# All K units of a cross-attention turned by VectorE and DMA in place of TensorE

## The chip, the cores and the metric

The kernel runs on one core of a Trainium2 chip. The metric is the device time of one execution in microseconds (us); lower is better. TensorE (PE in the profile, its weight loads PEld) multiplies, VectorE (DVE), ScalarE (ACT) and GpSimd (POOL) do the element work, SyncE (SP) issues nearly all DMAs.

## The reference, cut to what matters

The program is a two-layer Perceiver on 2 batches of 32 latent rows of 512 numbers, with a context of 2 x 512 rows. Layer 0 is a quantised mix with the context, a self attention and a mixture of experts. Layer 1 is a cross attention, a self attention and a low-rank feed-forward part. The change touches the cross attention's keys:

```
q = rmsnorm(x   @ Wq.T) as 32 heads of 128,  * q_norm_w
k = rmsnorm(ctx @ Wk.T) as  8 heads of 128,  * k_norm_w
v =         ctx @ Wv.T  as  8 heads of 128
scores = q @ k.T / sqrt(128) + mask
out = softmax(scores) @ v @ Wo.T
```

Keys and values hang on the context and the weights alone, so they can be computed at any time before the cross attention. The scores of a head need k with its 128 channels on the partitions, while the projection leaves context rows on the partitions: every k block has to be turned.

## The kernel before

**Units.** The K and V projections are cut into 32 units: 128 context rows times 512 output columns (4 heads), four quarters each, a quarter being three matmuls of 128x512 (the context and the weights are split into a high and a low part). Units 0 to 7 are V, 8 to 23 are the 16 K units, 24 to 31 are V again. A K unit's number among the K units is called v (or ki, k); v // 4 is its batch of four: (heads 0 to 3, context 0), (heads 0 to 3, context 1), (heads 4 to 7, context 0), (heads 4 to 7, context 1).

**The order on TensorE** is written out by hand. The chain of layer 0 and the first part of layer 1 stands in program order, and between its steps `fill(name)` issues the number of quarters that the table `FILL` gives for that place: `ln2` is the place of the second layer norm, `ffn1` to `ffn4` lie in the mixture of experts, `ln3` and `q0` around the query projection, `rest` takes what is left ahead of the scores, and `last` the final unit behind the first score. `WARM` gives numbers of matmuls without use; `first` stands at the very start, where the first weights are still on their way.

**A K unit's path.** When a unit's last quarter is done, ACT copies the bank to `kn` (three buffers, L1130) and squares it head by head with row sums (L1138); POOL takes mean + eps to the power -1/2 (L1333, L1337); one unit later DVE multiplies the four heads (L776). Then TensorE turns the unit with four transposes into bank 2 (L381, in the second quarter of the unit three later) and ACT copies the result to `kT` (L1121). On each engine all of that stands in one queue with the chain of the layers: the calls `evac(name)` on ACT, DVE and POOL stand where `fill(name)` stands on TensorE.

**Scores.** The loop over k = 0 to 15 (8 head groups x 2 contexts) is pipelined: score matmul k (L657), transposes of the probabilities of k - 2 (L667), products with V of k - 3 (L676). DVE adds the mask and takes the row minimum (L1019), ACT takes exponents (L1286), DVE divides (L1027), ACT copies the turned probabilities (L1295). After u = 5, 9 and 13 two output projections follow (L633), which read weight items 26 to 31; the last two groups' weights are `last_w`.

**Loads.** SP issues them in one queue, in program order: weight items into a ring of slots, each waiting until the slot's item before has been used (`load_item`); then the mask, into `kn`, once the last K unit has been turned; then, once all 32 units are done (`kv_unit_done`), `last_w`, the weights of the second self attention (`l1w`), `late`, `ag`, and item 31.

Of the kernel before, what the change touches and what calls it, by code (L numbers as in the profile page):

```python
# [60 lines left out]
FILL = [("start", 4), ("start2", 4), ("start3", 6), ("quant", 4), ("quant2", 10), ("mix", 7), ("mix2", 1), ("ln1", 1), ("heads", 3), ("soft1", 6), ("pv1", 3),  # L61
        ("ln2", 9), ("ln2b", 1), ("route", 0), ("ffn1", 2), ("ffn2", 0), ("ffn3", 3), ("ffn4", 2), ("ln3", 5), ("ln3b", 1), ("q0", 5), ("rest", 47), ("last", 4)]


WARM = [("first", 33), ("norm4", 5), ("turn4", 3), ("soft2", 9), ("pv2", 1), ("lo", 3), ("move", 2), ("norm5", 5), ("turn5", 3), ("rank", 2)]
# [3 lines left out]
K_FIRST = TILES  # L69
FILL_TO = {}  # L70
# [22 lines left out]
kv_unit_done kraw_ready kms_ready kms_eps rk_ready kn_ready kT_psum kT_ready v_ready  # L93
# [7 lines left out]
def build(nc, x_d, cst_d, fb_d, rw_d, ctx_d, kv_d, items_d, mask_d, late_d, ag_d, l1w_d, out_d):  # L101
    with ExitStack() as ctx:
# [24 lines left out]
        nmask = kn[:, 2, :]  # L127
# [13 lines left out]
        raw |= {("w", p): kraw[:, SLOT * p:SLOT * p + SLOT] for p in range(3)}  # L141
# [7 lines left out]
        DVE_SPLIT_AFTER = {14: (14, 15), 18: (16,), 21: (17,)}  # L149
# [8 lines left out]
        o7 = o5 + SLOT + L_N  # L158
        last_w = [lw[:, o:o + WIDE].rearrange("p (a n) -> p a n", n=HALF) for o in (o7, o4)]
# [70 lines left out]

        def slot(i):
            return ring[:, HOME[i], :] if HOME[i] < SLOTS else vraw[:, 0:SLOT]
# [8 lines left out]

        def turned(n):

            return key_of(n // 4 - 3) if n % 4 == 1 else None
# [31 lines left out]
        def _(sp):  # L276
# [9 lines left out]
            def load_raw(i):  # L286
                if i in ACT_LOADS:
                    return
                key, lo, n = PIECES[i]
                if key == ("w", 2):  # L290
                    wait_low(sp, 11)
                if key == ("w", 3):
                    sp.wait_ge(s["q2_ready"], B)
                sp.dma_start(raw[key][:, lo:lo + n], kv_d[key[1] + 2 * (key[0] == "w")][:, lo:lo + n])\
                  .then_inc(s[f"raw_in{i}"], 16)

# [26 lines left out]
            for i in range(9, ITEMS - 8 + SLOTS):  # L323
                load_item(i)
            sp.wait_ge(s["kT_psum"], KUNITS)
            for g in range(4):
                sp.dma_start(nmask[S * g:S * g + S, :], mask_d).then_inc(s["mask_in"], 16)
            sp.wait_ge(s["kv_unit_done"], UNITS)
            for i in range(2):
                sp.dma_start(last_w[i][:, :, 0:256], items_d[ITEMS - 2 + i].rearrange("p (a n) -> p a n", n=256))\  # L330
                  .then_inc(s[f"last_in{i}"], 16)
            for i in range(3):
                sp.dma_start(lastw[:, i, :], l1w_d[i]).then_inc(s[f"l1w_in{i}"], 16)
# [13 lines left out]
        def _(pe):  # L347
            def fill(name):

                n0, n1 = FILL_TO[name]
                for n in range(n0, n1):
                    u, kc = quarter(n)
                    part, tile = u // TILES, u % TILES
                    b, c = tile // 4, tile % 4
                    before = unit_before(u)
                    if kc == 0 and before is not None:
                        if key_of(before) is not None:
                            pe.wait_ge(s["kraw_ready"], key_of(before) + 1)  # L360
# [12 lines left out]
                    if kc == KC - 1:  # L373
                        mm.then_inc(s["kv_unit_done"], 1)
                    ki = turned(n)
                    if ki is not None:
                        pe.wait_ge(s["kn_ready"], ki + 1)
                        if ki >= 1:
                            pe.wait_ge(s["kT_ready"], ki)
                        for j in range(4):  # L380
                            mm = pe.transpose(ps[:, 2, P * j:P * j + P], kn[:, ki % 3, P * j:P * j + P], ident)  # L381
                        mm.then_inc(s["kT_psum"], 1)
# [46 lines left out]
            warm("first", 7, kn[:, 0, 0:256].bitcast(BF16), 140)  # L429
# [193 lines left out]
            pe.wait_ge(s["kT_ready"], KUNITS)  # L623
# [26 lines left out]
            for k in range(NU + 3):  # L650
                if k < NU:
                    g, b = k // B, k % B
                    if k >= 3:
                        pe.wait_ge(s["pmax_ready"], k - 2)
                    elif k:
                        pe.wait_ge(s["v_ready"], KUNITS - 2 + k)
                    pe.matmul(bank(SBANKS[k % 3]), qTx[:, g, b, :], kT[:, g, b, :],  # L657
# [101 lines left out]
        def _(dve):  # L759
# [8 lines left out]
            def evac(name):  # L768

                for u in ended(*FILL_TO[name]):  # L770
                    v = key_of(u - 1)
                    if v is not None:
# [4 lines left out]
                        ins.then_inc(s["kn_ready"], 1)  # L777
                    for i in DVE_SPLIT_AFTER.get(u, ()):
                        split(i)

            def split(i):
# [4 lines left out]
                dve.tensor_tensor(low[:, lo:lo + n], raw[key][:, lo:lo + n], hi[:, lo:lo + n].bitcast(F32),  # L786
                                  ALU.subtract).then_inc(s["low_done"], 1)
# [178 lines left out]
            inner(0)  # L966
            evac("ffn1")
# [34 lines left out]
            link(dve.tensor_scalar(nmask, nmask, -1.0, None, ALU.mult))  # L1002

# [108 lines left out]
        def _(act):  # L1112
            def evac(name):
                n0, n1 = FILL_TO[name]
                for n in range(n0, n1):
                    u, kc = quarter(n)
                    ki = turned(n)
                    if ki is not None:
                        act.wait_ge(s["kT_psum"], ki + 1)
                        g, b, c = 4 * (ki // TILES), ki % TILES // 4, ki % 4  # L1120
                        act.activation(kT[:, g:g + 4, b, P * c:P * c + P],  # L1121
                                       bank(2).rearrange("p (g n) -> p g n", g=4), ACT.Copy).then_inc(s["kT_ready"], 1)
# [25 lines left out]
            def split(i):  # L1148
# [5 lines left out]
                act.activation(hi_lo[key][0][:, lo:lo + n], raw[key][:, lo:lo + n], ACT.Copy)\  # L1154
# [302 lines left out]
```

## Time and profile before

| | us |
|---|---|
| median of 3 runs (240.08 to 240.15) | 240.08 |
| the profiled execution | 240.33 |
| its span, from the first to the last instruction | 238.40 |
| PE busy | 230.3 |
| ACT, DVE, POOL busy | 114.7, 112.6, 29.6 |

The profiled execution took 1.93 us more than its span and 0.25 us more than the median of the runs. PE is a matmul engine whose records overlap (a matmul's drain lies under the next one), so a stretch of PE is read by the chain of work that ended last, where pieces stand end to end.

### The profile page before, as it was taken

To read this page: it belongs to the slowest core of one execution; us is meant where nothing else is said; L and a number is where in the kernel's file an instruction comes from. 1 tells how busy PE (TensorE), PEld (TensorE's weight loads), DVE (VectorE), ACT (ScalarE), POOL (GpSimd) and SP (SyncE) were. 2 spreads that over 40 slices of the span, in tenths; PEclk is the share of its full clock that TensorE was granted. 3 is DMA by queue.
4 is the path that set the end of the run, shared out by engine and by line. 5 is a ranking of instruction groups with operands and counts; after the bars stand their busy time and mean duration, and the time that the engine had idled before them with its cause. 6 is when DMAs were issued, how large, how long until landed. Compare 5 with 4: busy or idle time off the path is not lost.

```text
span 238.4 us, 4424 instructions
## 1 busy us (share of the span) xinstructions
PE 230.3 (97%) x1725; PEld 156.2 (66%) x1725; DVE 112.6 (47%) x331; ACT 114.7 (48%) x320; POOL 29.6 (12%) x49
## 2 busy tenths in 40 slices
PE   6999999999999999999999999999999999999993
PEld 5878767778545565633577888875776767755551
DVE  1889816535497410624351420016652626066862
ACT  4579243755742341534488853236575666401210
POOL 1000011234202020331324320000000000000000
PEclk9999999999999999999999999999999999999998
DMA  6999988908799999979940001006999000023000
GB/s 211 371 402 419 418 357 294 410 10 293 301 352 382 425 430 419 422 246 419 411 199 0 0 4 44 0 0 208 397 420 377 14 0 0 3 51 129 5 3 22
DMA packets 12357, 52.86 MB, mean 222 GB/s; under 512 B 1264, under 2 KB 4720, under 8 KB 7344
## 3 DMA queue, kind: packets, MB, share of 16 engines
q1 hardware_dynamic: 11824, 51.72, 56.2%
q10 hardware_dynamic: 512, 0.85, 1.0%
q8 instruction: 14, 0.23, 0.4%
q14 instruction: 7, 0.06, 0.1%
HBM read 52.44 MB, written 0.13 MB: 221 GB/s over the span
## 4 chain that ended last, share of the span: by engine, by line
PE 89%; DVE 3%; ACT 3%; DMA 2%; issue 2%; DVEq 0%; ACTq 0%
PE ps L372 35%; PE ps L676 6%; PE ps L612 6%; PE ps L524 6%; PE ps L657 6%; PE ps L633 5%; PE ps L424 4%; PE ps L574 3%; PE ps L667 3%; PE ps L381 3%; PE ps L401 2%; DMA kT<-in_kv 2%; PE ps L646 2%; PE ps L733 1%; PE ps L476 1%
## 5 line engine op out<-in xcount | busy, mean ns | idle before, releaser
L372 PE MATMUL ps<-wsp,cts 128*128 128x512 f32 x372 | 93.3, 400 | 0.0
L372 PEld LDWEIGHTS ps<-wsp,cts 128*128 128x128 f32 x372 | 67.7, 188 | 16.4 <-issue 2.1
L1019 DVE CUSTOM_DVE_ANT_0 r<-ps,kn 128x512 f32<-128x512 f32 x16 | 11.1, 691 | 29.2 <-PE ps L657 29.2
L776 DVE TENSOR_SCALAR kn<-kn,sc 128x128 f32<-128x128 f32 x64 | 13.9, 279 | 13.8 <-POOL sc L1337 13.7
L1286 ACT ACTIVATE r<-r,sc 128x512 f32<-128x512 f32 x16 | 11.6, 724 | 16.1 <-DVE sc L1019 16.1
L1138 ACT ACTIVATE ksq<-kn 128x128 f32<-128x128 f32 x64 | 19.0, 298 | 0.5
L1143 ACT ACTIVATE V<-ps 128x512 f32<-128x512 f32 x16 | 9.3, 595 | 16.8 <-PE ps L372 16.8
L676 PE MATMUL ps<-r,V 128*128 128x128 f32 x128 | 17.0, 277 | 0.1
L1337 POOL TENSOR_TENSOR sc<-sc 128x4 f32<-128x4 f32 x16 | 16.6, 1039 | 1.3
L657 PE MATMUL ps<-kT,r 128*128 128x512 f32 x32 | 16.5, 602 | 0.0
L676 PEld LDWEIGHTS ps<-r,V 128*128 128x128 f32 x128 | 15.5, 192 | 0.5 <-ACT r L1295 0.5
L1130 ACT ACTIVATE kn<-ps 128x512 f32<-128x512 f32 x16 | 9.5, 595 | 10.5 <-PE ps L372 10.5
L667 PEld LDWEIGHTS ps<-cst,r 128*128 128x128 f32 x64 | 7.8, 141 | 8.8 <-issue 4.6
L1121 ACT ACTIVATE kT<-ps 128x512 f32<-128x512 f32 x16 | 9.4, 589 | 7.0 <-PE ps L381 7.0
L612 PE MATMUL ps<-ring,xT 128*64 128x512 f32 x56 | 12.7, 598 | 0.0
L1363 POOL TENSOR_TENSOR sc<-sc 128x1 f32<-128x1 f32 x2 | 1.1, 554 | 89.5 <-DVE sc L818 89.5
L1138 ACT ACTIVATION_READ_ACCUMULATOR ksq<-kn 128x1 f32 x64 | 12.0, 187 | 0.0
L1333 POOL TENSOR_SCALAR sc<-sc 128x4 f32<-128x4 f32 x16 | 4.2, 265 | 60.1 <-ACT ksq L1138 59.2
L524 PE MATMUL ps<-ring,xT 128*64 128x512 f32 x48 | 11.1, 595 | 0.0
L633 PE MATMUL ps<-ring,lastw 128*64 128x256 f32 x96 | 11.0, 382 | 0.0
L381 PE MATMUL ps<-cst,kn 128*128 128x128 f32 x64 | 9.6, 272 | 0.7 <-ACT kT L1121 0.7
L1295 ACT ACTIVATE r<-ps 128x512 f32<-128x512 f32 x16 | 9.3, 579 | 2.2 <-PE ps L667 2.1
(231 smaller groups left out, 303.2 us busy)
## 6 DMA issues: line engine op xcount, KB each, us to landing
ring<-in_items SPq DMA_DIRECT2D x28, 1024.0 KB, 8.0
lastw<-in_l1w SPq DMA_DIRECT2D x5, 1024.0 KB, 12.0
V<-in_items SPq DMA_DIRECT2D x4, 1024.0 KB, 8.8
kT<-in_kv SPq DMA_DIRECT2D x9, 256.0 KB, 7.1
V<-in_ctx SPq DMA_DIRECT2D x2, 1024.0 KB, 9.9
kT<-in_kv SPq DMA_DIRECT2D x4, 512.0 KB, 9.9
lastw<-in_items SPq DMA_DIRECT2D x2, 1024.0 KB, 7.6
r<-in_fb SPq DMA_DIRECT2D x1, 1408.0 KB, 5.8
```

The source lines that it names most:

```text
L372: mm = pe.matmul(unit_bank(u), a, w, start=(kc == 0 and q == 0), stop=(kc == KC - 1 and q == 2))
L381: mm = pe.transpose(ps[:, 2, P * j:P * j + P], kn[:, ki % 3, P * j:P * j + P], ident)
L524: mm = pe.matmul(ps[T * h:T * h + T, n, :], xT[:, 2 * a + k, :], w[:, k, h, :], start=(a == 0 and k == 0), stop=(a == 1 and k == 1))
L612: mm = pe.matmul(ps[T * h:T * h + T, (3, 4, 6, 7)[m], :], xT[:, 2 * a + k, :], w[:, k, h, :], start=(a == 0 and k == 0), stop=(a == 1 and ...
L633: mm = pe.matmul(halves(7)[h], otx[:, GH * g + j, :], w[:, j, 256 * h:256 * h + 256], start=(g == 0 and j == 0), stop=(g == KVH - 3 and j ...
L657: pe.matmul(bank(SBANKS[k % 3]), qTx[:, g, b, :], kT[:, g, b, :], start=True, stop=True).then_inc(s["sx_done"], 1)
L667: mm = pe.transpose(ps[:, (2, 5)[u % 2], P * j:P * j + P], pb[u % 3][:, P * j:P * j + P], ident)
L676: mm = pe.matmul(ps[:, 3 + u % 2, 0:P], V[:, g // 4, 4 * b + j, HD * (g % 4):HD * (g % 4) + HD], ptb[u % 2][:, P * j:P * j + P], start=(j ...
L776: ins = dve.tensor_scalar(cols, cols, rk[v % 2][:, g:g + 1], None, ALU.mult)
L1138: ins = act.activation(ksq[:, head], kn[:, k % 3, head], ACT.Square, scale=float(HD ** -0.5), accum_out=kms[k % 2][:, g:g + 1])
L1286: act.activation(pb[u % 3], pb[u % 3], ACT.Exp, bias=pmx[:, u:u + 1], scale=-1.0, accum_out=psm[:, u:u + 1]).then_inc(s["pexp_done"], 1)
L1337: pool.tensor_tensor(rk[k % 2], kms[k % 2], nhalf, ALU.pow).then_inc(s["rk_ready"], 1)
```

## The change

- TensorE's transposes of K units and ACT's copies to `kT` go. Right after its four multiplications DVE turns the unit in blocks of 32x32 with one instruction of 128x512. It writes with a step of 4 elements, so that the four units of a batch interleave in one block of 4 heads x 512 columns.
- A batch's block is parked: batch 0 where batch 1 goes, batch 1 where batch 2 goes, batch 2 where batch 3 goes, batch 3 in slot 0 of the ring. Four calls of `move_keys`, each with 16 DMAs of 32 partitions x 4 heads x 128 columns (64 KB), carry the 32-row blocks to the right partitions. Each call waits until its batch is turned and the move before it has landed. The scores of k = 0, 1, 8 and 9 wait for moves 0, 1, 2 and 3.
- The columns of the scores now stand in another order (column 4t + c of the bank is context row 128c + t). DVE reads the scores with a step of 4 elements and writes them in the old order.
- The mask goes to `xnw`, the place of the normalised rows, and is loaded earlier. Weight items 29 and 30 are loaded behind move 3 instead of ahead of the mask.
- `FILL`: four quarters go from `rest` to `soft1` (+1), `ln2` (+2) and `ln3` (+1). `WARM`: `first` is 101 matmuls of 44 columns instead of 33 of 140.
- The raw weights of K's second half are read to another part of `kT`; DVE's two splits of them come two instructions earlier, ahead of a K unit.

```diff
-FILL = [... ("soft1", 6), ("pv1", 3),
-        ("ln2", 9), ("ln2b", 1), ... ("ln3", 5), ("ln3b", 1), ("q0", 5), ("rest", 47), ("last", 4)]
+FILL = [... ("soft1", 7), ("pv1", 3),
+        ("ln2", 11), ("ln2b", 1), ... ("ln3", 6), ("ln3b", 1), ("q0", 5), ("rest", 43), ("last", 4)]
-WARM = [("first", 33), ...
+WARM = [("first", 101), ...
+MOVES = 16
...
-        nmask = kn[:, 2, :]
+        nmask = xnw[:, :]
...
+        k_blocks = (kT[:, 0:4, 1, :], kT[:, 4:8, 0, :], kT[:, 4:8, 1, :], ring[:, 0, :].rearrange("p (g n) -> p g n", g=4))
...
+            def move_keys(m):
+
+                sp.wait_ge(s["k_turned"], 4 * m + 4)
+                if m:
+                    sp.wait_ge(s[f"k_in{m - 1}"], 16 * MOVES)
+                g, b = 4 * (m // 2), m % 2
+                for i in range(4):
+                    src = k_blocks[m][S * i:S * i + S].rearrange("p g (j n) -> p j g n", j=4)
+                    for j in range(4):
+                        sp.dma_start(kT[S * j:S * j + S, g:g + 4, b, P * i:P * i + P], src[:, j])\
+                          .then_inc(s[f"k_in{m}"], 16)
...
-            for i in range(9, ITEMS - 8 + SLOTS):
+            for i in range(9, I_XO + 3):
                 load_item(i)
-            sp.wait_ge(s["kT_psum"], KUNITS)
+            sp.wait_ge(s["xT_ready"], 3)
             for g in range(4):
                 sp.dma_start(nmask[S * g:S * g + S, :], mask_d).then_inc(s["mask_in"], 16)
+            for m in range(3):
+                move_keys(m)
             sp.wait_ge(s["kv_unit_done"], UNITS)
...
+            move_keys(3)
+            sp.wait_ge(s["k_in3"], 16 * MOVES)
+            for i in range(I_XO + 3, ITEMS - 8 + SLOTS):
+                load_item(i)
...
-                    ki = turned(n)
-                    if ki is not None:
-                        pe.wait_ge(s["kn_ready"], ki + 1)
-                        if ki >= 1:
-                            pe.wait_ge(s["kT_ready"], ki)
-                        for j in range(4):
-                            mm = pe.transpose(ps[:, 2, P * j:P * j + P], kn[:, ki % 3, P * j:P * j + P], ident)
-                        mm.then_inc(s["kT_psum"], 1)
...
-            warm("first", 7, kn[:, 0, 0:256].bitcast(BF16), 140)
+            warm("first", 7, kn[:, 0, 0:256].bitcast(BF16), 44)
...
+                    if g % 4 == 0:
+                        pe.wait_ge(s[f"k_in{2 * (g // 4) + b}"], 16 * MOVES)
                     pe.matmul(bank(SBANKS[k % 3]), qTx[:, g, b, :], kT[:, g, b, :],
...
+                        dve.wait_ge(s["kn_ready"], v + 1)
+                        if v == 12:
+                            dve.wait_ge(s["item_used"], I_XO - 1)
+                        dve.transpose(k_blocks[v // 4].rearrange("p g (j r c) -> p c g j r", c=4, r=S)[:, v % 4],
+                                      kn[:, v % 3, :].rearrange("p (g j r) -> p g j r", j=4, r=S))\
+                           .then_inc(s["k_turned"], 1)
...
-                    dve.tensor_tensor_reduce(pb[u % 3], bank(SBANKS[u % 3]), nmask, 1.0, 3.0e38, ALU.add, ALU.min,
-                                             pmx[:, u:u + 1]).then_inc(s["pmax_ready"], 1)
+                    dve.tensor_tensor_reduce(rows_of[u % 3], bank(SBANKS[u % 3]).rearrange("p (n c) -> p c n", c=4), rows_of[3],
+                                             1.0, 3.0e38, ALU.add, ALU.min, pmx[:, u:u + 1]).then_inc(s["pmax_ready"], 1)
...
-                    ki = turned(n)
-                    if ki is not None:
-                        act.wait_ge(s["kT_psum"], ki + 1)
-                        g, b, c = 4 * (ki // TILES), ki % TILES // 4, ki % 4
-                        act.activation(kT[:, g:g + 4, b, P * c:P * c + P],
-                                       bank(2).rearrange("p (g n) -> p g n", g=4), ACT.Copy).then_inc(s["kT_ready"], 1)
...
                         if k >= 3:
-                            act.wait_ge(s["kT_psum"], k - 2)
+                            act.wait_ge(s["k_turned"], k - 2)
```

On TensorE, from the output projection of layer 0's attention (L424, L440 after the change) to the router's product (L512, L528): the quarters of `ln2`, the transposes of the normalised rows (L410, L426) and the quarter of `ln2b`. Before:

```order
L424 MATMUL ps<-ring,r 64x256 x8
L372 MATMUL ps<-wsp,cts 128x512 x3
L381 MATMUL ps<-cst,kn 128x128 x4
L372 MATMUL ps<-wsp,cts 128x512 x12
L381 MATMUL ps<-cst,kn 128x128 x4
L372 MATMUL ps<-wsp,cts 128x512 x12
L381 MATMUL ps<-cst,kn 128x128 x4
L410 MATMUL ps<-cst,xnw 128x64 x4
L372 MATMUL ps<-wsp,cts 128x512 x3
L512 MATMUL ps<-rw_t,xT 64x16 x8
```

After:

```order
L440 MATMUL ps<-ring,r 64x256 x8
L396 MATMUL ps<-wsp,cts 128x512 x33
L426 MATMUL ps<-cst,xnw 128x64 x4
L396 MATMUL ps<-wsp,cts 128x512 x3
L528 MATMUL ps<-rw_t,xT 64x16 x8
```

Three groups of four transposes have gone from this place, and two quarters (six matmuls) more stand in their stead.

On ACT at the same place, behind the unit that `pv1` ends: the K units whose last quarter lies in `ln2` (copy and squares), the copy of the turned rows `xT` (L1159, L1179), and the router's exponent. Before:

```order
L1130 ACTIVATE kn<-ps 128x512
L1138 ACTIVATE ksq,sc<-kn 128x128 x4
L1121 ACTIVATE kT<-ps 128x4x128
L1130 ACTIVATE kn<-ps 128x512
L1138 ACTIVATE ksq,sc<-kn 128x128 x4
L1121 ACTIVATE kT<-ps 128x4x128
L1159 ACTIVATE xT<-ps 128x256
L1215 ACTIVATE sc<-sc 128x16
```

After:

```order
L1150 ACTIVATE kn<-ps 128x512
L1158 ACTIVATE ksq,sc<-kn 128x128 x4
L1150 ACTIVATE kn<-ps 128x512
L1158 ACTIVATE ksq,sc<-kn 128x128 x4
L1150 ACTIVATE kn<-ps 128x512
L1158 ACTIVATE ksq,sc<-kn 128x128 x4
L1179 ACTIVATE xT<-ps 128x256
L1235 ACTIVATE sc<-sc 128x16
```

A third K unit has moved ahead of the copy of `xT`, and the copies to `kT` have gone.

On SP, from the last run of ring items to the weights of the second self attention. Before:

```order
L284 DMA ring<-in_items 128x2048 x7
L327 DMA kn<-in_mask 32x512 x4
L330 DMA lastw<-in_items 128x8x256 x2
L333 DMA lastw<-in_l1w 128x2048 x3
L334 DMA lastw<-in_late 128x1792
```

After:

```order
L290 DMA ring<-in_items 128x2048 x5
L345 DMA xnw<-in_mask 32x512 x4
L312 DMA kT<-kT 32x4x128 x48
L350 DMA lastw<-in_items 128x8x256 x2
L312 DMA kT<-ring 32x4x128 x16
L290 DMA ring<-in_items 128x2048 x2
L357 DMA lastw<-in_l1w 128x2048 x3
```

The 64 moves stand in the queue, 48 of them ahead of `last_w` and 16 behind, and two ring items stand behind all of them.

## Rows read from the trace of the kernel before

**Rows 1.** The page: busy time of the engines; the chain that ended last.

```profile
PE 230.3 (97%) x1725; PEld 156.2 (66%) x1725; DVE 112.6 (47%) x331; ACT 114.7 (48%) x320; POOL 29.6 (12%) x49
PE 89%; DVE 3%; ACT 3%; DMA 2%; issue 2%; DVEq 0%; ACTq 0%
```

**Rows 2.** The chain in order of time, K units: start, us taken, what, instructions.

```profile
62.55 0.57 PE ps L512 x16
...
125.63 0.63 PE ps L381 x4
126.26 2.76 PE ps L372 x12
129.02 0.43 PE ps L381 x4
...
145.40 12.27 PE ps L372 x54
```

**Rows 3.** Groups by shape: busy us, mean ns of one, idle before and its releaser.

```profile
L381 PE MATMUL ps<-cst,kn 128*128 128x128 f32 x64 | 9.6, 272 | 0.7 <-ACT kT L1121 0.7
...
L1048 DVE STREAM_TRANSPOSE r<-r 128x512 f32<-128x512 f32 x2 | 2.1, 1058 | 0.1
...
L900 DVE STREAM_TRANSPOSE r<-r 128x512 f32<-128x512 f32 x1 | 0.7, 711 | 0.0
```

**Rows 4.** The timeline of ACT in ln2: start, us, engine, line, operation.

```profile
59.49 0.60 ACT L1130 ACTIVATE kn<-ps 128x512 f32<-128x512 f32 x1 [0.78 <-PE ps L372]
...
61.31 0.58 ACT L1121 ACTIVATE kT<-ps 128x512 f32<-128x512 f32 x1
61.79 0.38 ACT L1159 ACTIVATE xT<-ps 128x256 f32<-128x256 f32 x1
```

**Rows 5.** The timeline of DVE and PE in the mixture of experts.

```profile
70.79 2.35 DVE L786 TENSOR_TENSOR wsp<-kT,wsp 128x1024 fp32r<-128x1024 f32 x2
...
73.78 1.12 DVE L959 SCALAR_TENSOR_TENSOR r<-r,sc,ps 128x128 f32<-128x128 f32 x4
...
76.90 0.66 PE L552 MATMUL ps<-cst,r 128*128 128x128 f32 x4
```

**Rows 6.** The timeline of the loop over scores.

```profile
163.55 0.66 PE L667 MATMUL ps<-cst,r 128*128 128x128 f32 x4 [0.44 <-DVE r L1027]
...
169.73 0.69 DVE L1019 CUSTOM_DVE_ANT_0 r<-ps,kn 128x512 f32<-128x512 f32 x1 [0.69 <-PE ps L657]
...
171.19 0.57 ACT L1295 ACTIVATE r<-ps 128x512 f32<-128x512 f32 x1
```

**Rows 7.** The chain in order of time, in the loop over scores.

```profile
172.32 0.89 PE ps L676 x8
...
181.20 1.05 PE ps L657 x2
...
200.60 0.19 ACT r L1286
```

**Rows 8.** The timeline of SP's queue: start and us of the issues.

```profile
110.22 0.33 SPq L284 DMA_DIRECT2D ring<-in_items  x1
...
145.43 1.73 SPq L327 DMA_DIRECT2D kn<-in_mask  x4
...
161.33 1.31 SPq L330 DMA_DIRECT2D lastw<-in_items  x2
```

**Rows 9.** DMA issues: KB each, median us from issue to landing.

```profile
kn<-in_mask SPq DMA_DIRECT2D x4, 64.0 KB, 1.8
...
lastw<-in_items SPq DMA_DIRECT2D x2, 1024.0 KB, 7.6
```

**Rows 10.** The timeline of PE at the start.

```profile
1.18 3.59 PE L401 MATMUL ps<-kn 128*128 128x140 bf16 x33 [1.18 <-DVE kn L833]
6.01 1.20 PE L390 MATMUL ps<-wsp,cts 128*128 128x512 f32 x4 [1.24 <-ACT wsp L1154]
15.75 0.29 PE L440 MATMUL ps<-r 64*128 64x64 bf16 x4
```

More of the change, by code:

```diff
@@ L57 @@
 ITEMS = 34
-FILL = [("start", 4), ("start2", 4), ("start3", 6), ("quant", 4), ("quant2", 10), ("mix", 7), ("mix2", 1), ("ln1", 1), ("heads", 3), ("soft1", 6), ("pv1", 3),
-        ("ln2", 9), ("ln2b", 1), ("route", 0), ("ffn1", 2), ("ffn2", 0), ("ffn3", 3), ("ffn4", 2), ("ln3", 5), ("ln3b", 1), ("q0", 5), ("rest", 47), ("last", 4)]
-WARM = [("first", 33), ("norm4", 5), ("turn4", 3), ("soft2", 9), ("pv2", 1), ("lo", 3), ("move", 2), ("norm5", 5), ("turn5", 3), ("rank", 2)]
+FILL = [("start", 4), ("start2", 4), ("start3", 6), ("quant", 4), ("quant2", 10), ("mix", 7), ("mix2", 1), ("ln1", 1), ("heads", 3), ("soft1", 7), ("pv1", 3),
+        ("ln2", 11), ("ln2b", 1), ("route", 0), ("ffn1", 2), ("ffn2", 0), ("ffn3", 3), ("ffn4", 2), ("ln3", 6), ("ln3b", 1), ("q0", 5), ("rest", 43), ("last", 4)]
+WARM = [("first", 101), ("norm4", 5), ("turn4", 3), ("soft2", 9), ("pv2", 1), ("lo", 3), ("move", 2), ("norm5", 5), ("turn5", 3), ("rank", 2)]
 UNITS, TILES = 32, 8
@@ L92 @@
 qsq_done qms_ready rq_ready qn_ready qnT_psum qTx_ready
-kv_unit_done kraw_ready kms_ready kms_eps rk_ready kn_ready kT_psum kT_ready v_ready
+kv_unit_done kraw_ready kms_ready kms_eps rk_ready kn_ready k_turned k_in0 k_in1 k_in2 k_in3 v_ready
 sx_done pmax_ready pexp_done pn_ready ptx_psum ptx_ready ox_done otx_ready
@@ L140, in build @@
         raw = {("c", b): kraw[:, SLOT * (2 + b):SLOT * (3 + b)] for b in range(B)}
-        raw |= {("w", p): kraw[:, SLOT * p:SLOT * p + SLOT] for p in range(3)}
+        raw |= {("w", p): kraw[:, SLOT * p:SLOT * p + SLOT] for p in range(2)}
         raw["w", 3] = vraw[:, SLOT:2 * SLOT]
@@ L148, in build @@
         ACT_SPLIT_AFTER = {4: (13,), 18: (16,), 21: (17,)}
-        DVE_SPLIT_AFTER = {14: (14, 15), 18: (16,), 21: (17,)}
+        DVE_SPLIT_AFTER = {18: (16,), 21: (17,)}
         lw = lastw.rearrange("p a n -> p (a n)")
@@ L229, in halves, with raw_of, like_raw @@
             return [ps[T * h:T * h + T, n, lo:lo + w] for h in range(2)]
+        def raw_of(key, lo, n):
+            return kT[:, 4 + lo // 512:4 + (lo + n) // 512, 1, :] if key == ("w", 2) else raw[key][:, lo:lo + n]
+        def like_raw(key, v):
+            return v.rearrange("p (a n) -> p a n", n=512) if key == ("w", 2) else v
         def slot(i):
@@ L240, in value_of @@
             return None if key_of(u) is not None else u if u < K_FIRST else u - KUNITS
-        def turned(n):
-            return key_of(n // 4 - 3) if n % 4 == 1 else None
         def quarter(n):
@@ L293, in load_raw @@
                     sp.wait_ge(s["q2_ready"], B)
-                sp.dma_start(raw[key][:, lo:lo + n], kv_d[key[1] + 2 * (key[0] == "w")][:, lo:lo + n])\
+                sp.dma_start(raw_of(key, lo, n), like_raw(key, kv_d[key[1] + 2 * (key[0] == "w")][:, lo:lo + n]))\
                   .then_inc(s[f"raw_in{i}"], 16)
+            def move_keys(m):
[8 more added lines that the diff above has]
+                          .then_inc(s[f"k_in{m}"], 16)
             for i in range(8):
@@ L622, in _ @@
             NU = KVH * B
-            pe.wait_ge(s["kT_ready"], KUNITS)
             pe.wait_ge(s["qTx_ready"], 8)
@@ L785, in split @@
                 hi, low = hi_lo[key]
-                dve.tensor_tensor(low[:, lo:lo + n], raw[key][:, lo:lo + n], hi[:, lo:lo + n].bitcast(F32),
-                                  ALU.subtract).then_inc(s["low_done"], 1)
+                dve.tensor_tensor(like_raw(key, low[:, lo:lo + n]), raw_of(key, lo, n),
+                                  like_raw(key, hi[:, lo:lo + n].bitcast(F32)), ALU.subtract).then_inc(s["low_done"], 1)
             def normalise(n):
@@ L966, in _ @@
             inner(0)
+            split(14)
+            split(15)
             evac("ffn1")
@@ L1002, in _ @@
             link(dve.tensor_scalar(nmask, nmask, -1.0, None, ALU.mult))
+            rows_of = [v.rearrange("p (c n) -> p c n", c=4) for v in (*pb, nmask)]
             dve.wait_ge(s["qnT_psum"], 4)
@@ L1153, in split @@
                     act.wait_ge(s["kv_unit_done"], TILES * (key[1] - 1))
-                act.activation(hi_lo[key][0][:, lo:lo + n], raw[key][:, lo:lo + n], ACT.Copy)\
+                act.activation(like_raw(key, hi_lo[key][0][:, lo:lo + n]), raw_of(key, lo, n), ACT.Copy)\
                    .then_inc(s["high_done"], 1)
```

## The prediction

> **What bounds the kernel now.** I read the page first. PE is busy 97% of the span and holds 89% of the chain that ended last; DVE and ACT are busy under half of it [rows 1]. So time is won where an instruction leaves TensorE's queue, or a wait of TensorE ends earlier; time on DVE, ACT or in a DMA costs only what it makes TensorE wait. The chain in order of time shows how K units look from there: twelve matmuls of a unit take 2.76 us, then four transposes 0.43 to 0.44 us, over and over; where no transposes stand between them, 54 matmuls take 12.27 us, 0.227 each, so 2.73 for twelve and 0.68 for a quarter [rows 2]. The groups by shape show the one wait that belongs to the transposes: 0.7 us before L381, ended by ACT's copy to `kT` [rows 3]. The four behind that wait take 0.63 us [rows 2].
>
> **What TensorE loses and gains.** All 64 transposes go: 16 times 0.44 = 7.0 us. The matmuls behind them come closer: 16 times (2.76 - 2.73) = 0.5, of which I take 0.4, since some units lie between other work already. The wait on ACT goes, 0.7, and with it the 0.2 by which the four behind it are long; ACT no longer has a copy to `kT`, so nothing takes that place. Quarters that only change their place cost the same 0.68 at the new one. In sum -8.3 us.
>
> **The moved quarters: a new wait in `ln2`.** ACT's queue now holds a third K unit ahead of the copy of `xT`. Before, the second unit's copy began at 59.49, ACT was free for the next copy at 61.31, 1.82 us later, and `xT` was copied from 61.79 to 62.17 [rows 4]; the router's product, which needs it, began at 62.55 [rows 2]. After, `ln2` begins 0.24 later (a quarter more and a group of transposes less in `soft1`). The second unit ends two groups of transposes (0.88) and one quarter (0.68) sooner within it, as that quarter now lies in `pv1`: 59.49 + 0.24 - 0.88 - 0.68 = 58.17. The third ends 2.73 later, at 60.90; ACT is free at 62.72, and `xT` is there at 63.10. TensorE could begin at 62.55 + 0.24 - 3 x 0.44 + 2 x 0.68 = 62.83. It waits some 0.3 us, and with the way from the copy to the product that 62.17 to 62.55 leaves room for at most 0.65; I take 0.4. Behind the waiting product stand all the experts' products, and DVE's router waits for it, so all of it moves together.
>
> **DVE's transposes.** The trace has two contiguous inputs of 128x512: 711 ns written densely, 1058 with a step [rows 3]. The new ones write with a step of 4 elements; 1058 is the nearer row, 711 the lower end. Sixteen are 17 us on an engine that idles half the span, but its queue is in order. The closest place is the experts' first gate: DVE ended it at 74.90 (73.78 + 1.12), and TensorE turned its result at 76.90, so 2.0 us lie free [rows 5]. One K unit stands ahead of the gate before and after, so one transpose is added, and the two splits of 2.35 us stay ahead of the gate [rows 5]. 0.9 us are left, 1.3 at the lower end. Cost: 0; without that cover, what goes beyond 2.0 us.
>
> The Trainium skill (Advanced Engine Details and Errata, Memory Cachelines) says that SBUF is read and written in lines of 16 bytes, PSUM in lines of 8, that two hits on a line are wanted, and that a new line for each access costs. A step of 4 fp32 is a new line each time, so by it these transposes are near 1058 and the read of the scores slows as well; the row with a step agrees for a write, and no row here shows it for a read of PSUM.
>
> **The scores read with a step.** L1019 takes 0.69 us [rows 6]. With the ratio of the two transposes, 1.49, it is 1.03 (+0.34); twice as long is +0.69; no slower is the other end. Inside the loop 0.5 us are free: ACT's copy, behind the exponent that waits for L1019, ends at 171.76 [rows 6], and the product that reads it begins at 172.32 [rows 7]. There is no cover at the loop's two ends, where DVE's second score stands before the first transposes (TensorE waits 0.44 for it [rows 6]) and the last exponent on the chain (200.60 [rows 7]). So +0.34 costs 0.7, and +0.69 costs 1.4 and some twelve times 0.19 inside, 3.7. I take +0.17, half way from nothing to the ratio: 0.3 us.
>
> **The moves.** SP issues item 28 at 110.22; the mask's four issues of 64 KB took 1.73 us, 0.43 each [rows 8], and each landed 1.8 us after its issue [rows 9]. They are the nearest row to the 64 KB of a move. Moves 0 to 2: mask until 112.3, then three times (16 x 0.43 + 1.8) = 26, so 138. The first score is at 157.7 before (145.40 + 12.27 [rows 2]), some 150 after: 12 us of cover. Move 3 waits for all units, 161.33 before [rows 8], 153.7 after; `last_w` takes 1.3 to issue and lands after 7.6 [rows 9]; sixteen issues end at 161.9, and the last lands at 164 to 168 behind `last_w`. The score k = 9 that waits for it stood at 181.20 [rows 7], now 173.6: 6 us of cover or more. Items 29 and 30 follow it and are read after that score. Cost: 0.
>
> **The start.** The warm-up of 33 times 140 columns took 3.59 us and left 1.24 us free until the first weights, which ACT delivers at 6.01 [rows 10]. By columns 101 x 44 take 3.45 us; if the weight load counts, the four of L440 (64 columns) took 0.29 us in all, 73 ns each with the drain of the last, so 7.4 us, 2.5 past the weights. I take the columns: cost 0.
>
> **Sum.** -8.3 + 0.4 + 0.3 = -7.6 us: 232.7 from the profiled execution's 240.33. That execution is 0.25 above the median of 240.08, so 232.5 is forecast for the runs.
>
> **Rivals.**
> - *The step in the scores stretches the loop*: L1019 at 1.03 us or more. The transposes' ratio speaks for it, the 0.5 us of free time against. 240.08 - 7.9 + 0.7 to 3.7: 232.9 to 235.9.
> - *The moves come late: slower.* If a DMA with 512-byte pieces needs t instead of 0.43 us, the chain of moves ends at 112.3 + 64t + 4 x 1.8, once moves 0 to 2 reach past 155. Score k = 9 begins to wait at t = 0.84 and all of the gain is gone at t = 0.96. At t = 1.1 it ends at 189.9, 16 us late: 249. For it speaks that every move waits for the one before it; against it the mask's 0.43, with landings that overlap later issues. The Trainium skill (DMA: Bandwidth & Descriptors, Rules for kernel authors) holds that transfers under 64 KB are mostly overhead and should be merged; these are at that mark, and by its fixed 2 us for each, paid one after another, an estimate of 64 moves is over 130 us. The mask's row does not show them so.
> - *A wait early on*: the weight load bounds the warm-up (2.5 us), or DVE's queue passes the 2.0 us at the gate. 233 to 236.
> - *More than the sum*: ACT and DVE are freer, no wait in `ln2`: 231.0 to 231.9.
>
> **How the numbers follow.** Forecast 0.6 (its own range 231.9 to 233.2); the step 0.17; moves late 0.1, of which 0.08 slower and 0.02 within 0.2%; an early wait 0.08; more 0.05. A change under 0.2% (0.5 us) can't be told from none on this kernel. Faster 0.9, same 0.02, slower 0.08. The range 231.6 to 236.0 takes in the forecast, the step's two bounds and the early waits, and leaves out the late moves and the best case.
>
> **What would show it.** PE without L381 and `rest` at 0.68 us a quarter; a wait of 0.3 to 0.6 us at the router's product, released by ACT's `xT`; DVE's transposes at about 1.06 us; L1019 near 0.69 to 0.86; SP's issues of moves near 0.43 us and no wait of the scores for a DMA. I am wrong if PE idles before k = 0, 1, 8 or 9, if L1019 passes 1.2 us, or if the first products begin after 6.1.

## The result, and the profile after

The changed kernel takes 233.96 us (median of 4 executions, 233.46 to 234.10) against 240.10 in the same session: a ratio of 0.9742, interval [0.9726, 0.9757]. The forecast was 232.5 with a range of 231.6 to 236.0. The direction and the range held, but 233.96 lies outside the forecast's own 231.9 to 233.2, in the part of the range that stood there for the rivals; of the 7.6 us that the sum promised, 6.1 came.

The page of the changed kernel (busy time, and the chain that ended last):

```profile
PE 225.2 (97%) x1729; PEld 151.7 (65%) x1729; DVE 129.9 (56%) x347; ACT 106.5 (46%) x304; POOL 29.4 (13%) x49
PE 88%; DVE 4%; ACT 2%; issue 2%; DMA 2%; POOL 1%; DVEq 0%; POOLq 0%; ACTq 0%
```

It is still a kernel that TensorE bounds [rows 1]. PE's busy time fell by 5.1 us, and a busy sum does not tell why it fell by less than the 7.0 us of transposes. The chain in order of time does (start, us taken, what), at the start and around the first score. After:

```profile
5.83 2.08 PE ps L406 x4
7.90 1.71 PE ps L409 x4
9.61 1.45 PE ps L412 x4
11.06 6.84 PE ps L396 x30
...
64.91 0.65 PE ps L528 x16
...
79.39 0.58 PE ps L568 x4
...
122.31 29.29 PE ps L396 x129
151.61 0.86 PE ps L674 x2
```

The same view of before, at the start:

```profile
6.01 1.20 PE ps L390 x4
7.20 0.91 PE ps L393 x4
8.11 0.91 PE ps L396 x4
9.02 6.80 PE ps L372 x30
```

This splits the result into three pieces:

| stretch | before | after | difference |
|---|---|---|---|
| span's start to the 13th product | 9.02 | 11.06 | +2.04 |
| 13th product to the first score | 148.65 | 140.55 | -8.10 |
| first score to the span's end | 80.7 | 80.7 | 0.0 |

(Before, the first score stands at 145.40 + 12.27 = 157.67 [rows 2].) The middle piece is the change as it was reckoned, the last shows no price for the score's step, and the first is a loss that the prediction put at nothing: the first twelve products, the same instructions, take 5.23 us instead of 3.01. They wait for nothing in between. TensorE's timeline at the start shows how they run (start, us, engine, line, operation):

```profile
1.18 3.88 PE L417 MATMUL ps<-kn 128*128 128x44 bf16 x101 [1.18 <-DVE kn L856]
5.83 2.08 PE L406 MATMUL ps<-wsp,cts 128*128 128x512 f32 x4 [0.76 <-ACT wsp L1174]
```

and the windows of one microsecond count them (busy us and, in brackets, the instructions that begin; the number behind the engines is the granted clock). Before, the stretch from 7 to 8 us:

```profile
7.00:8.00 1.00, 1.00 (x6) 0.80 (x5) 0.96 (x2) 0.71 (x3) 0.00 (x0) 1.00 1.03 397
```

After:

```profile
7.00:8.00 1.00, 1.00 (x4) 0.81 (x3) 0.89 (x3) 0.77 (x2) 0.00 (x0) 1.00 1.07 342
```

PE is full in both, but begins some 4 matmuls of 512 columns per microsecond where it began 6. 1.71 us for four is 0.427 each, which is 512 columns at 1.2 GHz; 0.227 [rows 2] is the higher level, 2.4 GHz, with a small surplus. The granted clock reads 1.00 in both, so at the start of a span that column does not show the level; the spacing of the matmuls does. The level rises during L412 (four in 1.45 us), near 10.7 us, and stays up. A start is called fast below where the first products run some 0.23 us apart. The experiments time the 13th product by the start of its record in the timeline, which is 0.16 us earlier than in the chain: 8.86 before, 10.90 after.

The other lines that answer to the prediction's steps. Groups by shape (busy us, mean ns, idle before):

```profile
L798 DVE STREAM_TRANSPOSE kT<-kn 128x512 f32<-128x512 f32 x12 | 13.3, 1110 | 0.4
L1045 DVE CUSTOM_DVE_ANT_0 r<-ps,xnw 128x512 f32<-128x512 f32 x16 | 11.1, 691 | 34.0 <-PE ps L674 34.0
```

TensorE's waits (us in total, times, longest), DVE's last gate instructions of the first experts in the timeline, and SP's queue:

```profile
PE ps L528 <- ACT xT L1179: 0.3, 1, 0.3
```

```profile
77.35 1.12 DVE L982 SCALAR_TENSOR_TENSOR r<-r,sc,ps 128x128 f32<-128x128 f32 x4
```

```profile
114.24 35.21 SPq L312 DMA_DIRECT2D kT<-kT  x48
155.26 1.33 SPq L350 DMA_DIRECT2D lastw<-in_items  x2
156.69 11.81 SPq L312 DMA_DIRECT2D kT<-ring  x16
169.92 0.84 SPq L290 DMA_DIRECT2D ring<-in_items  x2
```

### The profile page after: what moved, and what is told of

It is laid out like the page before. It is cut to its first block, busy times and chain, and to the rows that moved or that the text cites. A ratio compares the mean times of both kernels' runs of the same rounds, so it can differ in the third digit from the quotient of the medians.

```text
span 232.3 us, 4489 instructions
## 1 busy us (share of the span) xinstructions
PE 225.2 (97%) x1729; PEld 151.7 (65%) x1729; DVE 129.9 (56%) x347; ACT 106.5 (46%) x304; POOL 29.4 (13%) x49
## 4 chain that ended last, share of the span: by engine, by line
PE 88%; DVE 4%; ACT 2%; issue 2%; DMA 2%; POOL 1%; DVEq 0%; POOLq 0%; ACTq 0%
PE ps L396 34%; PE ps L693 6%; PE ps L628 6%; PE ps L540 6%; PE ps L674 6%; PE ps L648 5%; PE ps L440 4%; PE ps L590 3%; PE ps L684 3%; PE ps L417 2%; DMA kT<-in_kv 2%; PE ps L661 2%; PE ps L618 1%; POOL sc L1357 1%; PE ps L406 1%
## 5 line engine op out<-in xcount | busy, mean ns | idle before, releaser
L396 PE MATMUL ps<-wsp,cts 128*128 128x512 f32 x372 | 89.5, 395 | 0.0
L396 PEld LDWEIGHTS ps<-wsp,cts 128*128 128x128 f32 x372 | 68.7, 188 | 17.0 <-issue 2.1
L1045 DVE CUSTOM_DVE_ANT_0 r<-ps,xnw 128x512 f32<-128x512 f32 x16 | 11.1, 691 | 34.0 <-PE ps L674 34.0
L798 DVE STREAM_TRANSPOSE kT<-kn 128x512 f32<-128x512 f32 x12 | 13.3, 1110 | 0.4
L684 PE MATMUL ps<-cst,r 128*128 128x128 f32 x64 | 9.8, 275 | 0.5 <-DVE r L1053 0.4
```

Of the source, the lines that this page charges most:

```text
L684: mm = pe.transpose(ps[:, (2, 5)[u % 2], P * j:P * j + P], pb[u % 3][:, P * j:P * j + P], ident)
L798: dve.transpose(k_blocks[v // 4].rearrange("p g (j r c) -> p c g j r", c=4, r=S)[:, v % 4], kn[:, v % 3, :].rearrange("p (g j r) -> p g j ...
```

## The experiments

All times are medians beside the kernel before on the same chip (239.94 in the first four, 240.03 in the next four, 240.31 in the last four).

### Where the 2.0 us at the start come from

**1. The warm-up of before, in the changed kernel.**

```diff
-WARM = [("first", 101), ...        warm("first", 7, kn..., 44)
+WARM = [("first", 33), ...         warm("first", 7, kn..., 140)
```

> The changed kernel with the warm-up of before: 33 matmuls of 140 columns in place of 101 of 44; all else as changed. Theory A (clock): the 44-column warm-up leaves TensorE at the lower of its clock levels (512 columns every 427 ns until about 10.5 us, 227 after), so the first products pay for it. The starts of the first twelve then stand 0.23 apart again, the 13th product starts near 8.9 instead of 10.9, and the time falls by 2.0 to 2.2 us, to 231.8 to 232.0. Theory B (data): the first products are slow because of what is read or loaded beside them at the start (the raw weights lie elsewhere, loads come at other times). Then nothing changes: 234.0, 13th product near 10.9.

Measured: 233.45 us, ratio 0.9731 [0.9679, 0.9783]. The 13th product starts at 9.01 us as theory A has it, 1.9 earlier, and the first score at 149.5 in place of 151.4. (In this trace the whole warm-up still runs at the lower level, and the first two products are slow; the level rises at the third, at 6.7 us.) But only some 0.5 us arrive at the end. The chain shows where the rest is lost again, in a group that the edit does not touch (the low-rank feed-forward part):

```profile
217.95 0.40 PE ps L742 x28
218.35 1.00 issue
219.35 0.39 PE ps L742 x4
```

In the changed kernel the 32 matmuls of L742 take 0.58 us in one piece; here TensorE stands still for 1.00 us between two of them, waiting for nothing that the chain shows. From the first matmul of L742 to the first of L750 it takes 2.33 us (217.88 to 220.21), against 1.11 in the changed kernel (219.78 to 220.89); that is nearly all that was lost.

**2. The narrow warm-up, in the kernel before.**

```diff
-WARM = [("first", 33), ...         warm("first", 7, kn..., 140)
+WARM = [("first", 101), ...        warm("first", 7, kn..., 44)
```

> The kernel before with nothing changed but its warm-up: 101 matmuls of 44 columns in place of 33 of 140. Theory A (clock): it gets the same slow start, 2.0 to 2.2 us more, 242.1 to 242.3. Theory B (data): its first products are as before, 240.1.

Measured: 242.34, ratio 1.0091 [1.0057, 1.0124]. The slow start comes with the warm-up alone: the four first products take 2.07 us and the 13th starts at 10.17 instead of 8.86. A standstill of 1.03 us (L725, the same group) is in the time too, so its agreement with theory A's number is partly by chance. Theory B falls in both runs.

**3 and 4. The narrow warm-up made longer; no warm-up.**

```diff
-WARM = [("first", 101), ...
+WARM = [("first", 124), ...        # run 3
+WARM = [("first", 0), ...          # run 4
```

> The changed kernel with 124 warm-up matmuls of 44 columns in place of 101, so that they last until the first weights are there. Theory A in the form that narrow matmuls do not raise the clock: the start stays slow, 233.8 to 234.1. Theory A in the form that the idle 0.76 us behind the warm-up is what keeps the clock low: the first products run at 0.23 each and the time is 231.8 to 232.0. Theory B: 234.0.

> The changed kernel with no warm-up at the start. Theory A (narrow matmuls are worth no more than none): 234.0, the clock rises where it does after the 44-column warm-up, near 10.5 us. If the narrow matmuls do bring the rise forward in part, it comes later, and the time is up to 1 us more. Theory B: 234.0.

Measured: 232.81 (232.63 to 232.93), ratio 0.9689 [0.964, 0.9738], with 124; 233.84 (233.17 to 234.35), ratio 0.973 [0.9684, 0.9776], with none. So the 101 narrow matmuls are worth no more than none, and the kernel with 23 more of them is over a microsecond faster. That narrow matmuls cannot raise the clock is wrong: with 124 it rose inside the warm-up.

```profile
1.18 4.11 PE L417 MATMUL ps<-kn 128*128 128x44 bf16 x124 [1.18 <-DVE kn L856]
5.68 1.19 PE L406 MATMUL ps<-wsp,cts 128*128 128x512 f32 x4 [0.39 <-ACT wsp L1174]
```

At the lower level 124 x 44 columns would take 4.55 us, not 4.11, and the first four products then ran at 0.23 to 0.34 each. The windows from 4.0 to 4.5 us count the warm-up matmuls that begin, first in run 3, then in the changed kernel:

```profile
4.00:4.50 0.50, 0.50 (x27) 0.50 (x24) 1.00 0.99 369
```

```profile
4.00:4.50 0.50, 0.50 (x20) 0.50 (x17) 1.00 1.09 418
```

In run 3 the spacing falls from 0.037 to 0.025 us at 3.8 us. Up to 4.86 us this kernel issued the same matmuls as the changed one, whose clock did not rise by then. So the 23 further matmuls did not bring about the rise in this execution; they came after it. The moment of the rise differs between executions that have done the same work. The Trainium skill (TensorE: Matmul & The Clock Gate, Part 1: The HAM clock gate) says as much, that the point of transition varies from run to run; the two traces agree.

**5 to 7, and 12. Gap or width.** Four more warm-ups in the changed kernel: 101 x 53, 33 x 162, 28 x 140 and 31 x 140 columns.

```diff
-WARM = [("first", 101), ...        warm("first", 7, kn..., 44)
+WARM = [("first", 101), ...        warm("first", 7, kn..., 53)    # run 5
+WARM = [("first", 33), ...         warm("first", 7, kn..., 162)   # run 6
+WARM = [("first", 28), ...         warm("first", 7, kn..., 140)   # run 7
+WARM = [("first", 31), ...         warm("first", 7, kn..., 140)   # run 12
```

> The changed kernel with 101 warm-up matmuls of 53 columns instead of 44: as many instructions as the changed kernel has, but they last until the first weights come. Theory G (gap): what keeps the clock low into the first products is the idle time between the end of the warm-up and the first weights, not the width. Then the clock is up at the first products or soon after, the 13th product starts at 8.5 to 9.2 in place of 10.9, and all executions lie at 232.5 to 233.0. Theory W (width): 53 columns are as narrow as 44, the start stays slow, 233.8 to 234.1. Theory C (code): PE's 1.0 us standstill in the middle of L742's group comes with the number of PE instructions ahead of it; here that number is the changed kernel's, so it stays away.

> The changed kernel with 33 warm-up matmuls of 162 columns: wide, no gap before the first weights, and 68 matmuls fewer in PE's code. Theory G and theory W both: a fast start, 13th product at 8.5 to 9.2. Theory C (code): with as many instructions as the run with 33 of 140 columns it has the standstill of 1.0 us in L742's group and 0.23 at L731 again, so it ends 0.9 to 1.3 us above the run with 101 of 53, at 233.4 to 234.1. If the standstill came from the kernel's start being early instead (loads of the late weights not there), the run with 101 of 53 shows it too and both take the same time.

> The changed kernel with 28 warm-up matmuls of 140 columns in place of 33: wide, but they end 0.6 us sooner, so that about 1.1 us lie idle before the first weights. Theory G (gap): the start is slow in nearly all executions, 13th product at 10 to 11, times of 234 or more, at least 0.7 above the run with 33 of 140 (233.45). Theory W (width): as the run with 33 of 140, 233.3 to 233.6.

> The changed kernel with 31 warm-up matmuls of 140 columns: at the lower clock they end where the 101 of 44 columns end (last start at 4.8 us, against 4.86), so the idle time before the first weights is the same and only the width differs. The standstill of 1.0 to 1.2 us in L742's group, which the runs with few warm-up matmuls have, is counted off. Theory G (gap alone): slow starts in nearly all executions, spans of 233 or more. Theory W+G (width counts too): most executions start fast, with spans of 231 to 231.8.

Measured:

| warm-up | median, all | ratio | 13th product | standstill late |
|---|---|---|---|---|
| 101 x 53 | 232.96 (232.36 to 233.17) | 0.9703 [0.9684, 0.9722] | 8.43 | none |
| 33 x 162 | 234.58 (233.39 to 235.42) | 0.977 [0.9731, 0.981] | 8.76 | 0.86 |
| 28 x 140 | 233.67 (232.79 to 234.46) | 0.9735 [0.9699, 0.9771] | 8.49 | 0.54 |
| 31 x 140 | 233.44 (233.27 to 235.41) | 0.9729 [0.9693, 0.9765] | 8.57 | 0.68 |

Two things follow. First, the rise comes at another moment in each trace. Read from the spacing of the matmuls, it came at 3.8 us in run 3; with 101 x 53 at 4.2, 6.0, 4.7, 5.6 and 6.7 us (runs 5 and 8 to 11), though all five issue the same warm-up; with 140 columns at 4.1 (the kernel before), 6.7 (run 1), 4.1 (run 7) and 4.0 (run 12); with 162 near the first product, which begins at 5.91 (run 6); with 101 x 44 at 9.2 (run 2) and 10.7 (the changed kernel); without a warm-up at 11.0. Where the level had risen inside the warm-up, the idle time behind it did not bring it down, in run 12 over a microsecond:

```profile
1.18 3.35 PE L417 MATMUL ps<-kn 128*128 128x140 bf16 x31 [1.18 <-DVE kn L856]
5.71 1.20 PE L406 MATMUL ps<-wsp,cts 128*128 128x512 f32 x4 [1.18 <-ACT wsp L1174]
```

Where it had not, the warm-ups that run up to the first weights saw it rise by the third product (runs 6, 8, 10 and 11; run 1 too, idle for 0.47 us), while 101 x 44, idle for 0.6 to 0.8 us behind the warm-up, saw it only at 9.2 and 10.7. By their times all eight executions of 124 x 44 and 101 x 53 in runs 3 and 5 started fast (232.36 to 233.17), and none of the four of 101 x 44 did (233.46 to 234.10). That the slow start goes when this narrow warm-up lasts until the first weights is thus shown. Whether its idle gap (theory G) or its length decides is not: all begin at 1.18 us, so a longer one has the smaller gap.

That the width counts besides (theory W+G) is not shown either. 31 x 140, with about as much idle time at the lower level as 101 x 44, has its times in two bunches, four of 233.27 to 233.50 and two of 234.96 and 235.41, and 28 x 140 likewise two and two. Read as fast and slow starts that is six fast of ten. But 33 x 162, without a gap, has two times of 235.29 and 235.42 beside 233.39 and 233.87, and 3 of the 27 executions of the kernel before that were measured beside these runs lie 1.2 to 2.1 us above their median; no trace shows a slow one of any of these.

Second, a standstill of 0.5 to 1.0 us around L742 is in the traces of the kernels with 1656 to 1661 matmuls (runs 1, 6, 7 and 12) and with 1793 (run 2), and in none of those with 1628, 1725 to 1729 or 1752. Theory C, that it goes with the number of instructions, holds in these; the 64 transposes that leave and the 68 matmuls that come nearly balance (1725 and 1729), so the change itself has no such loss. The traces also show where it stands: behind the 28th matmul of L742 with 33 warm-up matmuls (runs 1 and 6), behind the 30th with 31 (run 12), and with 28 (run 7) behind all 32 and one more:

```profile
218.49 0.32 PE ps L417
218.81 0.54 issue
```

In these four kernels that is the same matmul counted from the program's first. And in all five traces with a standstill one transfer of 16 KB in the queue that the page calls `instruction` ends 1.35 to 1.54 us before TensorE goes on; in run 1 it goes from 216.69 to 218.00, and TensorE goes on at 219.35. The window from 216.6 to 218.4 of run 1 has no other DMA:

```profile
q8 instruction: 1, 0.02, 4.6%
```

So TensorE probably waits for its next instructions there. The other traces have such transfers too, at other places and without a standstill, and no run takes one away, so this is argued and not shown. The 0.25 us of "issue" at L731 that the chain has in runs 1 to 4 and 9 to 12 are no standstill: in these eight traces five matmuls have no record, among them the warm-up matmul between the two groups of L731, and the groups start 0.99 us apart in run 9 as they do, with 0.98, in the changed kernel, where that record is there.

An even earlier start brings little. In run 5 the next chain takes over, from a transfer of raw weights through DVE and POOL:

```profile
2.58 7.70 DMA kT<-in_kv
...
15.76 0.43 DVE r L876
16.24 0.29 PE ps L456 x4
```

Before, that product stood at 15.75 [rows 10]. TensorE waits 0.84 us for DVE here, and 0.45 to 0.74 in runs 3, 10 and 12. When DVE is done differs between the traces, though: in run 7 it was done by 15.33, and the 13th product at 8.49 was followed by no wait. How much of a start before 8.9 us is kept thus differs from one execution to the next.

### The moved quarters

**8 and 9.** Both with 101 x 53: two of `ln2`'s quarters behind the transposes of the normalised rows; and the whole table of before.

```diff
-("ln2", 11), ("ln2b", 1)
+("ln2", 9), ("ln2b", 3)                                             # run 8
-("soft1", 7) ... ("ln2", 11) ... ("ln3", 6) ... ("rest", 43)
+("soft1", 6) ... ("ln2", 9) ... ("ln3", 5) ... ("rest", 47)         # run 9
```

> 101 matmuls of 53 columns, and two of ln2's eleven quarters moved behind the transposes of the normalised rows (ln2 9, ln2b 3). ACT's third K unit then ends behind the copy of xT in its queue. If the wait of 0.3 us of the router's product for xT is on the path, it goes and the time is 0.3 below the run with 101 of 53 (232.2 to 232.6). Rival: the wait moves on, to the router's vector work or the experts' first gate, and the time is the same.

> 101 warm-up matmuls of 53 columns and the table of quarters of the kernel before (soft1 6, ln2 9, ln3 5, rest 47): the four quarters stay ahead of the scores. Theory M (the quarters' new places cost only the wait of 0.3 us for xT): that wait goes, nothing else changes, 0.3 below the run with 101 of 53 (232.96): 232.4 to 232.8. Rival: with the quarters late the K units end up to 2.7 us later, the moves with them, and scores wait for a move: 233.5 or more, with a wait of L674 for a DMA.

Measured: run 8 232.19, ratio 0.9676 [0.9661, 0.969]; run 9 232.31, ratio 0.9665 [0.9635, 0.9695]. The starts of these traces differ, so the stretch behind them is compared, from the first matmul of L465 to the first score: 123.6 us in the changed kernel (27.8 to 151.4), 123.6 in run 5 (26.5 to 150.2), 123.2 in run 8 (26.0 to 149.2), 123.7 in run 9 (25.8 to 149.5). Run 8 gains 0.4, and its TensorE no longer waits for `xT`; the three quarters behind the turned rows cover ACT's work:

```profile
60.15 0.39 PE ps L426 x4
60.54 2.27 PE ps L396 x9
62.81 0.58 PE ps L528 x16
```

Run 9 loses the same wait and gains nothing in this stretch, which neither expectation had. (Its median lies 0.65 us below run 5's, on another chip; in the two traces that difference lies ahead of L465, at 25.8 against 26.5, where the two tables are the same.) A wait of the same size appears where `soft1` now lacks its seventh quarter, and TensorE comes early for DVE's turned probabilities:

```profile
46.99 0.72 DVE r L923
47.71 0.04 issue
47.76 1.43 PE ps L511 x32
```

So `soft1`'s quarter pays 0.3 us and `ln2`'s two cost 0.3. No score waits for a move in run 9: the K units' end, counted from the scores, was not what the quarters moved. Run 8 is the best version here by what its trace shows; its interval lies below the changed kernel's, though not below run 9's.

### The moves

**10.** With 101 x 53, half of the transfers cut in two by heads, 24 DMAs per move.

```diff
-MOVES = 16
+MOVES = 24
...
-                        sp.dma_start(kT[..., g:g + 4, b, ...], src[:, j])
+                        n = 2 if i % 2 else 4
+                        for h in range(0, 4, n):
+                            sp.dma_start(kT[..., g + h:g + h + n, b, ...], src[:, j, h:h + n])
```

> 101 warm-up matmuls of 53 columns; half of a move's 64 KB transfers cut in two, so that a move has 24 DMAs in place of 16, with the same bytes. At the 0.645 us per issue that the changed kernel shows, the first three moves end near 165, the fourth near 184. Theory of the prediction (SP pays by the DMA, with 5 us to spare now): score k = 9, which would stand at 173.8, waits some 10 us for the last move, and the time is 241 to 244. Rival (the time of a move goes by bytes, not by DMAs): no wait, 232.8 to 233.2.

Measured: 243.89, ratio 1.0154 [1.0118, 1.019], slower than before. TensorE's waits and the windows around score k = 9:

```profile
PE ps L676 <- DMA kT<-ring: 9.0, 1, 9.0
```

```profile
176.30:182.80 6.50, 0.00 (x0) 0.00 (x0) 0.00 (x0) 0.00 (x0) 0.00 (x0) 0.50 0.25 61
182.80:186.50 3.70, 3.66 (x11) 2.55 (x12) 1.46 (x5) 0.84 (x3) 0.00 (x0) 0.50 0.76 239
186.50:190.00 3.50, 3.50 (x22) 2.45 (x22) 1.46 (x5) 1.76 (x4) 0.00 (x0) 1.00 1.01 417
```

Eight more DMAs a move, with the same bytes, and the score waits 9.0 us. The median is 10.9 above run 5; the rest is the clock: after the idle stretch the granted clock is 0.50, the lower level, until 186.5, and from k = 9 to k = 11 TensorE takes 6.25 us (182.84 to 189.09), against 4.48 in run 5 (173.77 to 178.25), 1.8 more. The rival that the moves come late is thus real, and its threshold near. Ahead of the wait's end the chain shows SP's issues, the last eight of them of 32 KB:

```profile
179.59 0.60 SPq L314
180.23 0.60 SPq L314
180.87 1.84 DMA kT<-ring
```

They cost 0.60 us each, as those of 64 KB do.

### The steps of four elements

**11.** With 101 x 53, transposes that write without a step and scores read without one. The keys come out in another order, so this kernel leaves the right assignment of keys out; its traffic and instructions are the same.

```diff
-dve.transpose(k_blocks[v // 4].rearrange("p g (j r c) -> p c g j r", ...)[:, v % 4], ...
+dve.transpose(k_blocks[v // 4].rearrange("p g (c j r) -> p c g j r", ...)[:, v % 4], ...
-bank(SBANKS[u % 3]).rearrange("p (n c) -> p c n", c=4)
+bank(SBANKS[u % 3]).rearrange("p (c n) -> p c n", c=4)
```

> 101 warm-up matmuls of 53 columns; DVE's transposes write without a step and the scores are read without one, so that the keys' columns and channels come out in another order than the reference has. Theory (neither step is on the path): the transposes fall from 1.11 to about 0.71 us, L1045 stays at 0.69, the time stays at 232.8 to 233.2. Rival (the step in PSUM is paid in the loop): L1045 falls below 0.69 and the time by 0.3 or more.

Measured: 232.70, ratio 0.9686 [0.9651, 0.9722], as run 5.

```profile
L1045 DVE CUSTOM_DVE_ANT_0 r<-ps,xnw 128x512 f32<-128x512 f32 x16 | 11.1, 691 | 34.3 <-PE ps L674 34.3
L798 DVE STREAM_TRANSPOSE kT<-kn 128x512 f32<-128x512 f32 x12 | 8.5, 711 | 0.4
```

The step costs a transpose 0.4 us (1110 against 711 ns) and a score's read of PSUM nothing (691 in both). Both are off the path.

## Why the prediction was right, and which terms were off

- **What TensorE loses** (-8.3, and +0.4 for `ln2`): right. The stretch from the 13th product to the first score is 8.10 us shorter; the wait for `xT` is 0.30, taken as 0.4, so the rest is 8.4. A quarter in `rest` costs 29.29 / 43 = 0.68, and the one added in `soft1` 0.67 (21 matmuls take 5.00 us in the chain where 18 took 4.33), as forecast. What was not seen is that `soft1`'s quarter earns its place, since without it another 0.3 us wait opens (run 9).
- **DVE's transposes** (cost 0): right to the tenth. 1110 ns stood against an assumed 1058; the first gate ends at 77.35 + 1.12 = 78.47, TensorE turns its result at 79.39, and 0.9 us are left of 2.0 [rows 5].
- **The scores read with a step** (+0.3): mis-sized, 0. The ratio of two transposes was carried from a write in SBUF to a read of PSUM, and does not hold there. The Trainium skill's rule (Advanced Engine Details and Errata, Memory Cachelines) agrees for the transposes' write; for this read, which the prediction took it to slow as well, the runs show no cost, and the measurement decides.
- **The moves** (cost 0): right, on too low a price. SP needs 0.60 us for an issue, and the next follows 0.64 to 0.65 after the last, against 0.43 taken from the mask, so the sign "near 0.43" did not come. The last move has landed by 169.92, where SP goes on to item 29, and k = 9 starts at 175.07: 5.1 us of cover are left. The prediction's formula gives at 1.5 times 0.645 us per former DMA 112.3 + 64 x 0.97 + 7.2 = 181.6; in run 10 the wait ended at 182.8. Moves are in fact paid one by one for the issue, but landings (median 2.0 us on the page for moves 0 to 2) overlap later issues except between moves. The Trainium skill's fixed 2 us for each (DMA: Bandwidth & Descriptors, Anatomy of one DMA — SWDGE (gpsimd) path) were fitted to transfers that GpSimd issues; the prediction's estimate from them, paid one after another, does not hold for these.
- **The start** (cost 0): the step that failed. "I take the columns: cost 0" was near enough on the warm-up's length, 3.88 us where 3.45 were forecast: it ended at some 5.0 us, well ahead of the weights at 5.83, and the rival with 73 ns per weight load was wrong. What was left out is what those matmuls are for: the level at which the first products run. Rows 10 had it in plain sight: 33 matmuls of 140 columns took 3.59 us, 0.109 each, where the higher level would give 140 / 512 x 0.227 = 0.062, so even the old warm-up ran mostly at the lower level and rose only near its end. Cost: +2.04 in place of 0. The sign given for this step ("if the first products begin after 6.1") could not show it: they began early and ran slowly.

With the measured terms the sum is -8.1 + 2.0 + 0.0 = -6.1 us, which is the difference of the spans (238.4 and 232.3). The forecast's miss of 1.5 us is this +2.0, less 0.3 for the step in the scores and 0.2 in the other terms. That the stated range still holds the result is in part luck: it reached up to 236.0 for a slower loop over the scores and for early waits, none of which came, and the loss that did come was not among them.

## What to carry to other kernels

A warm-up is judged by the spacing of the first real matmuls behind it, not by whether it ends in time; at a kernel's start a busy sum and the granted-clock column can both look full while TensorE runs at half its rate. Let it run until the data is there (run 5 gained 1.0 us from 53 columns in place of 44), and look whether the next chain can use the earlier start. Transfers cut small are cheap only as long as SP's queue ends ahead of their reader: count issues times the time from one to the next, and where the cover ends, add the clock's fall to the wait.

## What the runs showed of the hardware

- DVE reads 128x512 fp32 from PSUM with a step of 4 elements in the 691 ns that it takes without; written to SBUF with that step, a transpose takes 1110 instead of 711 ns.
- A transfer within SBUF costs SP 0.60 us to issue with 64 KB and with 32 KB, against 0.43 for the mask's 64 KB from HBM [rows 8]. The mask's rows are in one piece and those of a move are not; which of the two makes the difference no run shows.
- Five traces that issue the same warm-up of 101 x 53 columns see TensorE's level rise at 4.2 to 6.7 us; once it had risen, 1.18 us of idle time did not bring it down (run 12), while after 9.0 us the granted clock was 0.50 (run 10).
- TensorE can stand still for 0.5 to 1.0 us within a group of matmuls, at a place that is fixed by the number of matmuls ahead of it in the program, 1.35 to 1.54 us after a 16 KB transfer of instructions has ended. That it waits for these instructions is likely and not shown.
